# Five short-head attentions: scores over 128 rows, queries placed among zeros by DMA, and another place for a transposition

## The chip, the cores and the metric

One Trainium2 chip, and the program runs on one of its cores. The metric is the device time of one execution of the whole program in microseconds (us). Traces come from the hardware profiler; their times count from the first instruction.

## The reference, cut to what matters

The program is a decoder of four layers, each with three sublayers (a mixer or self-attention, a cross-attention, a feed-forward part), every one followed by `x = layernorm(x + sublayer(x))`, for x of shape 8 x 128 x 256. The change touches five of the twelve sublayers, those that are attentions with short heads: L0_xattn and L3_xattn (32 heads of 8), L1_xattn, L2_attn and L3_attn (16 heads of 16). Each computes, per batch b and head h,

```python
s = einsum('bhqd,bhkd->bhqk', q, k) * SCALE      # L2_attn masks the later keys
p = softmax(s, axis=-1)
o = einsum('bhqk,bhkd->bhqd', p, v)
```

L1_xattn does it twice, with one softmax over 112 keys and one over the 16 last.

## The kernel before, in words

`attend` runs the five stages, each in a block of its own after `project` (or the blocks of `two_part_attention`) has made QT and KT: queries and keys with the 256 head dimensions on the 128 partitions in two chunks, and tokens along the columns. A unit is 16 heads of a batch: with heads of 8 one chunk of one batch (16 units in a stage), with heads of 16 both chunks (8 units). The 128 partitions fall into four row groups of 32; a row group r holds 4 heads of 8 or 2 of 16.

Per unit u the engines do this:

- GpSimd (POOL), `score_operands` (L729 to L734): QR, a copy of the queries rounded for the matmul, and K1, the keys once for each head of a row group, zero outside that head's rows. `exponent_operands` (L737 to L741) makes Q1 in the same manner.
- TensorE (PE), `score` (L755 to L774): for row group r, scores of 4 heads, 128 queries by 512 columns: one matmul of 512 columns (heads of 8) or two of 256 that add up (heads of 16). It contracts over the 32 rows of the group. L2_attn adds a mask by a further matmul over 128 rows (L774). Two PSUM banks take turns: r = 0 and 2 write bank 1, r = 1 and 3 write bank 0.
- VectorE (DVE), `row_maximum` (L912 to L916): the negated maximum of each row; after r = 3, L932 and L933 split these limits into two bf16 pieces.
- PE, `turn_limits` (L777 to L779): the pieces are transposed into bank 0, ScalarE (ACT) copies them out (L874).
- PE, `exponent` (L781 to L793): the scores anew with keys along the partitions, four row groups side by side, each fp32 matmul as two instructions; L2_attn adds four mask matmuls over 128 rows (L793). `limit` (L795 to L802) adds the limits, 16 small matmuls over 32 rows. ACT then exponentiates all (L883).
- PE, `read` (L804 to L818): the values times the probabilities, 32 instructions that write 32 columns of the array each. ACT copies (L869), `turn_read` (L820 to L828) transposes, DVE divides (L898, L904).

The order on PE is written out by hand, for unit u: turn_limits(u), score(u+1, 0), score(u+1, 1), exponent(u), score(u+1, 2), limit(u), score(u+1, 3), turn_read(u-2), read(u-1). score(u+1, 1) overwrites bank 0 and so waits until ACT has copied the transposed limits; score 2 and 3 wait until the maxima of score 0 and 1 are taken. SyncE (SP) only loads one constant in this block (L722).

Of the kernel before, what the change touches and what calls it, by code (L numbers as in the profile page):

```python
# [18 lines left out]
F32 = mybir.dt.float32  # L19
# [9 lines left out]
P = 128  # L29
B = 8  # L30
D = 256
# [249 lines left out]
def joined(parts):  # L281
# [15 lines left out]
    "conv_ready", "conv_silu", "x_turned", "dtx_ready", "z_psum", "z_ready", "pair_ready", "decay_psum",  # L297
    "decays_ready", "cb_psum", "mixed_ready", "y_part", "y_copied", "square_ready", "gated_ready", "squares_summed",
    "sums_ready", "sums_used", "wq_ready", "wT_psum", "wT_ready", "spread_ready",
    "masked_ready", "limits_ready", "limitsT_psum", "limitsT_ready", "exponents_ready", "values_spread",  # L300
    "read_psum", "read_copied", "read_turned",
)

# [291 lines left out]
    return V[:, :, :heads * parts * (hd + 1)].rearrange("p b (h k n) -> p b h k n", h=heads, k=parts)  # L595


def project(p, QT, KT, V, rope, cross, scale, biased, heads):

    nc, s, bank = p.nc, p.s, p.bank  # L600
    kinds = []
    for name in ("wq", "wk"):
        for c in range(DC):
            for half in range(2):
                kinds.append((name, (c, half), "dve" if rope or biased else ("act", "dve")[half]))
                if rope:
                    kinds.append((name + "_swapped", (c, half), "dve"))
    kinds += [("wv", j, "dve" if biased else "act") for j in range(B // 2)]
    tiles = Tiles(p, kinds)
    with ExitStack() as ctx, nc.Block(no_gpsimd_drain=True) as block:  # L610
        turned = ctx.enter_context(nc.sbuf_tensor(f"turned_{p.sub}", [P, 2, 512], F32))
        hd = D // heads
        by_head = value_columns(V, heads, hd)
        values = lambda j: by_head[:, 2 * j:2 * j + 2, :, 0, :hd]
        of_head = lambda a: a.rearrange("p (b h n) -> p b h n", b=2, h=heads)

        @block.gpsimd
        def _(pool):
            nc.gpsimd.memset(by_head[:, :, :, 0, hd], 1.0)
            nc.gpsimd.memset(V[:, :, heads * (hd + 1):], 0.0)  # L620

        @block.sync
        def _(sync):
            p.load_next(sync)

        @block.tensor
        def _(pe):
            for n, (name, k, _) in enumerate(kinds):
                tiles.wait_bank_free(pe, n)
                src, chunks = (p.ctxT[:, :].rearrange("p (k t) -> p k t", k=1), 1) if cross and name[:2] != "wq" else (p.XT, DC)  # L630
                w = p.wc(name, chunks)
                if name == "wv":
                    for b in (2 * k, 2 * k + 1):
                        for i in range(chunks):
                            ins = nc.tensor.matmul(bank[n % 8][:, b % 2 * D:(b % 2 + 1) * D], src[:, i, b * P:(b + 1) * P],
                                                   w[:, i, :], start=(i == 0), stop=(i == chunks - 1))
                else:
                    c, half = k
                    for i in range(chunks):
                        ins = nc.tensor.matmul(bank[n % 8][:, :], w[:, i, c * P:(c + 1) * P],  # L640
                                               src[:, i, half * 512:(half + 1) * 512], start=(i == 0), stop=(i == chunks - 1))
                ins.then_inc(s.tile_ready.up(), 1)

        @block.scalar
        def _(act):
            for n, name, k in tiles.of("act"):
                act.wait_ge(s.tile_ready.sem, s.tile_ready.at(n))
                if name == "wv":
                    ins = nc.scalar.copy(values(k), of_head(bank[n % 8][:, :]))
                else:  # L650
                    dst = (QT if name == "wq" else KT)[:, k[0], k[1] * 512:(k[1] + 1) * 512]
                    ins = nc.scalar.mul(dst, bank[n % 8][:, :], scale if name == "wq" else 1.0)
                ins.then_inc(s.tile_out_act.up(), 1)

        @block.vector
        def _(dve):
            for n, name, k in tiles.of("dve"):
                dve.wait_ge(s.tile_ready.sem, s.tile_ready.at(n))
                if name == "wv":
                    for b in range(2):  # L660
                        bv = p.w("bv").rearrange("p (h n) -> p h n", h=heads)
                        ins = nc.vector.tensor_tensor(by_head[:, 2 * k + b, :, 0, :hd],
                                                      bank[n % 8][:, b * D:(b + 1) * D].rearrange("p (h n) -> p h n", h=heads), bv, ALU.add)
                    ins.then_inc(s.tile_out_dve.up(), 1)
                    continue
                half = slice(k[1] * 512, (k[1] + 1) * 512)
                dst = (QT if name[:2] == "wq" else KT)[:, k[0], half]
                times = scale if name[:2] == "wq" else 1.0
                if not rope:
                    b = p.w("b" + name[1])[:, k[0]:k[0] + 1] if biased else 0.0  # L670
                    ins = nc.vector.tensor_scalar(dst, bank[n % 8][:, :], b, times, ALU.add, ALU.mult)
                elif name in ("wq", "wk"):
                    ins = nc.vector.scalar_tensor_tensor(dst, bank[n % 8][:, :], times, p.cos[:, half], ALU.mult, ALU.mult)
                else:
                    part = turned[:, n // 2 % 2, :]
                    p.dve_chain.then(dve, nc.vector.scalar_tensor_tensor(part, bank[n % 8][:, :], times, p.sin[:, half],
                                                                         ALU.mult, ALU.mult))
                    ins = nc.vector.tensor_tensor(dst, dst, part, ALU.add)
                ins.then_inc(s.tile_out_dve.up(), 1)
    p.close()  # L680


def attend(p, QT, KT, V, O, heads, causal=False, parts=((0, P),), beside=None):

# [12 lines left out]
    with ExitStack() as ctx, nc.Block(no_gpsimd_drain=True) as block:  # L699
# [16 lines left out]
        score_bank = lambda r: scores[(r + 1) % 2]  # L716
        turned = scores[0].bitcast(BF16)[:, 0:P]
        group = lambda r: slice(32 * r, 32 * r + 32)

        @block.sync  # L720
        def _(sync):
            sync.dma_start(pick_bits[:, :], p.dram["pick"][:, (np_ - 1) * 4 * P:np_ * 4 * P]).then_inc(s.loaded.up(16), 16)  # L722

        @block.gpsimd
        def _(pool):
# [3 lines left out]
            def score_operands(u):  # L729
                b, c0 = u // per_b, (u % per_b) * span  # L730
                t = slice(b * P, (b + 1) * P)
                nc.gpsimd.tensor_copy(QR[:, b % 2, c0:c0 + span, :], QT[:, c0:c0 + span, t])
                for c in range(c0, c0 + span):
                    nc.gpsimd.tensor_tensor(K1[:, b % 2, c, :, :], KT[:, c:c + 1, t].broadcast_to([P, per_row, P]), spread_heads, ALU.mult  # L734
                                            ).then_inc(s.operands_ready.up(), 1)
# [19 lines left out]
        def _(pe):  # L755
            def score(u, r):
                b, c0 = u // per_b, (u % per_b) * span

                if r == 0:
                    pe.wait_ge(s.operands_ready.sem, s.operands_ready.at(b * DC + c0 + span - 1))  # L760
                    if u:
                        pe.wait_ge(s.negmax_ready.sem, s.negmax_ready.at(4 * (u - 1) + 2))
                elif r == 1:
                    if u:
                        pe.wait_ge(s.limitsT_ready.sem, s.limitsT_ready.at(u - 1))
                else:
                    pe.wait_ge(s.negmax_ready.sem, s.negmax_ready.at(4 * u + r - 2))
                n = per_row * P
                for k in range(span):
                    ins = nc.tensor.matmul(score_bank(r)[:, k * n:(k + 1) * n], QR[group(r), b % 2, c0 + k, :],  # L770
                                           K1[group(r), b % 2, c0 + k, :, :].rearrange("p h k -> p (h k)"), start=(k == 0),
                                           stop=(k == span - 1 and not causal))
                if causal:
                    ins = nc.tensor.matmul(score_bank(r)[:, :], p.c16("ident"), p.c16("after_row"), start=False, stop=True)  # L774
# [60 lines left out]
            pe.wait_ge(s.loaded.sem, s.loaded.at(15))  # L835
            for u in range(U + 2):
                more, here = u + 1 < U, u < U
                if here:
                    turn_limits(u)
                if more:  # L840
                    score(u + 1, 0)
                if u >= 2 and np_ == 2:
                    turn_read(u - 2)
                if more:
# [94 lines left out]
def attention_sublayer(p, heads, rope=False, cross=False, biased=False, causal=False):  # L939
    nc = p.nc  # L940
    with ExitStack() as ctx:
        sb = lambda name, shape, dt=F32: ctx.enter_context(nc.sbuf_tensor(f"{name}_{p.sub}", shape, dt))
        QT, KT, V = sb("QT", [P, DC, T]), sb("KT", [P, DC, T]), sb("V", [P, B, D + heads + 32])
        O = sb("O", [P, B, D])
        project(p, QT, KT, V, rope, cross, float((D // heads) ** -0.5), biased, heads)
        attend(p, QT, KT, V, O, heads, causal)
        epilogue(p, O=O, bias=p.w("bo") if rope or biased else None, last=p.last)


def two_part_attention(p):  # L950
# [5 lines left out]
    with ExitStack() as ctx:  # L956
        sb = lambda name, shape, dt=F32: ctx.enter_context(nc.sbuf_tensor(f"{name}_{p.sub}", shape, dt))
        QT, KT, V = sb("QT", [P, DC, T]), sb("KT", [P, DC, T]), sb("V", [P, B, 2 * (D + H) + 32])
        O = sb("O", [P, B, D])
        ternary = p.ternary  # L960
        with ExitStack() as inner:
            sb2 = lambda name, shape, dt=F32: inner.enter_context(nc.sbuf_tensor(name, shape, dt))
# [10 lines left out]
            with nc.Block(no_gpsimd_drain=True) as block:  # L973
# [5 lines left out]
                def _(pool):  # L979
                    pool.wait_ge(s.query_weights.sem, s.query_weights.at(0))  # L980
                    nc.gpsimd.memset(V[:, :, 2 * (D + H):], 0.0)
                    for k in range(2):
                        nc.gpsimd.tensor_copy(value_columns(V, H, hd, 2)[:, :, :, k, hd], p.c("part")[:, k:k + 1]
                                              .rearrange("p (o h) -> p o h", o=1).broadcast_to([P, B, H]))
# [165 lines left out]
                    pe.wait_ge(s.sums_ready.sem, s.sums_ready.at(0))  # L1150
                    nc.tensor.matmul(bank[0][:, 0:3], p.c("ones"), ternary.sums[:, :], start=True, stop=True).then_inc(s.spread_ready.up(), 1)
            p.close()
        attend(p, QT, KT, V, O, H, parts=((0, n_main), (n_main, P)), beside=ternary.round_part)
        epilogue(p, O=O, bias=p.w("bo"), last=p.last)


# [1972 lines left out]
```

## Time and profile before

| what | value |
| --- | --- |
| median of 3 runs | 1826.9 us (1826.01 to 1831.19) |
| the profiled execution: its own time, and its span | 1825.41 us, 1823.5 us |
| busy share of the span | PE 85%, PE weight loads 61%, DVE 72%, ACT 45%, POOL 25% |
| mean granted clock of TensorE | 0.925 |
| the five stages of `attend`, from the load of the constant to the last division | 606.0 to 680.8, 953.1 to 1020.3, 1114.6 to 1178.3, 1551.0 to 1593.9, 1636.6 to 1711.4 us |

The stages are L0_xattn, L1_xattn, L2_attn, L3_attn and L3_xattn in this order, 324 us of the span together. A weight load (PEld) and its matmul (PE) have a record each; the start of a load says when TensorE's queue came to that matmul, and it can wait there for a semaphore. In the timeline like neighbours are merged (x8), and the brackets tell how long the engine was idle before and what ended it.

### The profile page before, as it was taken

The page shows a single profiled execution, that of the slowest core. Times are in us where ns is not written, and L with a number is a line of the kernel's source. Part 1 is how long each engine was busy: PE and PEld are TensorE (multiplying, and loading weights), DVE is VectorE, ACT ScalarE, POOL GpSimd, SP SyncE. Part 2 cuts the span into 40 slices and gives each one's busy share as a digit, 9 for nine tenths or more (in the row PEclk, how much of TensorE's full clock was granted, in tenths as well). Part 3 has the DMA queues.
Part 4 walks back from the last instruction along what each step waited for, and adds up shares of the span by engine and source line. Part 5 has one row for each costly group of instructions (what it writes and reads, how often), then busy time and mean ns, then how long its engine had stood idle before and what let it go on. Part 6 is the DMA issues. An engine that isn't in the chain of part 4 may idle for free. (4 is left out here: it accounts for less than half of the span.)

```text
span 1823.5 us, 30128 instructions
## 1 busy us (share of the span) xinstructions
PE 1544.6 (85%) x11018; PEld 1117.9 (61%) x11070; DVE 1315.6 (72%) x2274; ACT 826.5 (45%) x1288; POOL 461.4 (25%) x531
## 2 busy tenths in 40 slices
PE   6899999999899998467788769989998759889863
PEld 5678888888796566122366535678775426646631
DVE  3199999999774765699788584457676853657697
ACT  3366677666523463444344321433334232526544
POOL 2233344433242440255215102310000000405200
PEclk9999999999899998678889989999999899999975
DMA  4000000000000000100010002010000330010000
GB/s 157 24 22 29 29 29 29 26 23 23 13 1 11 4 3 7 38 0 0 0 53 2 30 14 105 2 39 10 12 18 9 110 99 29 5 62 2 2 1 24
DMA packets 18150, 49.83 MB, mean 27 GB/s; under 512 B 2035, under 2 KB 8436, under 8 KB 16886
## 3 DMA queue, kind: packets, MB, share of 16 engines
q1 hardware_dynamic: 18038, 48.31, 7.7%
q8 instruction: 74, 1.21, 0.3%
q14 instruction: 38, 0.31, 0.1%
HBM read 47.26 MB, written 1.05 MB: 26 GB/s over the span
## 5 line engine op out<-in xcount | busy, mean ns | idle before, releaser
L2248 DVE SCALAR_TENSOR_TENSOR arena<-psum,arena 128x1016 f32<-128x1016 f32 (+2 forms) x240 | 303.3, 1264 | 34.6 <-ACT arena L2185 28.9
L915 DVE TENSOR_REDUCE limits<-psum 128x4 f32<-128x512 f32 (+2 forms) x256 | 147.9, 619 | 79.0 <-PE psum L770 48.7
L2094 PE MATMUL psum<-ssm_XT_hi,ssm_split 128*128 128x512 f32 x640 | 194.2, 405 | 11.3 <-POOL ssm_split L2053 5.7
L883 ACT ACTIVATE PT<-psum 128x1024 f32<-128x1024 f32 x112 | 108.6, 1021 | 106.4 <-PE psum L801 106.4
L2094 PEld LDWEIGHTS psum<-ssm_XT_hi,ssm_split 128*128 128x128 f32 x640 | 115.6, 191 | 36.7 <-POOL ssm_split L2053 8.9
L2185 ACT ACTIVATE arena<-psum,arena 128x1024 f32<-128x1024 f32 x80 | 89.1, 1114 | 106.0 <-PE psum L2094 104.6
L770 PE MATMUL psum<-K,QR 32*128 32x256 f32 (+1 forms) x320 | 113.0, 422 | 7.4 <-DVE limits L915 5.0
L2052 POOL TENSOR_TENSOR ssm_split<-arena,const 128x256 fp32r<-128x256 f32 x80 | 58.4, 730 | 197.9 <-PE psum L2094 195.1
L2094 PE MATMUL psum<-ssm_XT_lo,ssm_split 128*128 128x512 f32 x320 | 100.5, 395 | 0.0
L427 PE MATMUL psum<-const 128*128 128x512 bf16 x240 | 74.1, 420 | 19.0 <-PEq L610 5.0
L2939 POOL TENSOR_TENSOR fed<-dtx,b_all 128x1024 f32<-128x1024 f32 x16 | 67.3, 4207 | 83.6 <-DVE state L3016 51.6
L1341 ACT ACTIVATE probs_g<-psum,negmax_g 128x128 f32<-128x128 f32 x128 | 45.2, 365 | 86.1 <-PE psum L1298 58.7
L770 PEld LDWEIGHTS psum<-K,QR 32*128 32x128 f32 x320 | 53.1, 190 | 40.6 <-DVE limits L915 18.9
L3016 DVE TENSOR_TENSOR_SCAN state<-decay,fed 128x1024 f32<-128x1024 f32 x32 | 71.4, 2271 | 2.4 <-POOL fed L2939 2.4
L789 PE MATMUL psum<-Q,KT 32*128 32x256 f32 (+1 forms) x640 | 72.8, 504 | 0.4
L817 PE MATMUL psum<-PT,V 128*32 128x128 f32 x2048 | 70.7, 284 | 2.6 <-DVE O L909 2.6
L2952 PE MATMUL psum<-bc_parts,selector 96*128 96x512 bf16 x64 | 21.6, 468 | 60.2 <-DVE read L3024 40.0
L2960 PE MATMUL psum<-read,const 128*128 128x512 f32 x128 | 71.6, 712 | 0.9 <-DVE read L3024 0.9
L2194 ACT ACTIVATE ssm_bc<-arena 128x1024 f32<-128x1024 f32 x56 | 59.4, 1061 | 24.6 <-DVE arena L2248 24.0
L2094 PEld LDWEIGHTS psum<-ssm_XT_lo,ssm_split 128*128 128x128 f32 x320 | 60.6, 189 | 13.8
L741 POOL TENSOR_TENSOR Q<-QT,const 128x256 f32<-128x256 f32 (+1 forms) x80 | 61.6, 782 | 12.0 <-DVE pieces L933 12.0
L734 POOL TENSOR_TENSOR K<-KT,const 128x256 fp32r<-128x256 f32 (+1 forms) x80 | 63.6, 806 | 0.0
(484 smaller groups left out, 3700.0 us busy)
## 6 DMA issues: line engine op xcount, KB each, us to landing
expert_mask<-in_expert_masks SPq DMA_DIRECT2D x32, 256.0 KB, 2.8
arena<-in_ssm_in SPq DMA_DIRECT2D x16, 384.0 KB, 3.0
arena<-in_L_xattn SPq DMA_DIRECT2D x1, 5120.0 KB, 15.9
arena<-in_ssm_in SPq DMA_DIRECT2D x16, 256.0 KB, 3.0
arena<-in_L_ffn SPq DMA_DIRECT2D x1, 2592.0 KB, 9.1
arena<-in_L_xattn SPq DMA_DIRECT2D x2, 1280.0 KB, 9.2
arena<-in_L_ffn SPq DMA_DIRECT2D x1, 2176.0 KB, 9.0
ssm_gated<-in_ssm_z SPq DMA_DIRECT2D x4, 512.0 KB, 5.4
```

The source lines that it names most:

```text
L427: p.nc.tensor.matmul(bank[:, :], p.c16("ident"), p.c16("after_row"), start=True, stop=True)
L770: ins = nc.tensor.matmul(score_bank(r)[:, k * n:(k + 1) * n], QR[group(r), b % 2, c0 + k, :], K1[group(r), b % 2, c0 + k, :, :].rearrange( ...
L789: nc.tensor.matmul(exponents[r][:, k * n:(k + 1) * n], KT[group(r), c0 + k, b * P:(b + 1) * P], Q1[group(r), b % 2, c0 + k, :, :].rearrang ...
L817: ins = nc.tensor.matmul(raw_bank(k)[group(r), slot * P:(slot + 1) * P], V[:, b, at:at + 32], PT[:, u % 2, r, slot, :], start=True, stop=True)
L883: nc.scalar.activation(PT[:, u % 2, 2 * k:2 * k + 2, :, :].rearrange("p r h q -> p (r h q)"), p.psum[:, (2 + 2 * k) * 512:(4 + 2 * k) * 51 ...
L915: ins = nc.vector.tensor_reduce(limits[:, u % 2, r, :, k], score_bank(r)[:, :].rearrange("p (h k) -> p h k", h=4)[:, :, lo:hi], AX.X, ALU. ...
L2094: ins = nc.tensor.matmul(bank[tile_bank(r, tile) + half][:, :], w_part(tile, kw, c), x_part(kx, c, slice(half * 512, (half + 1) * 512)), s ...
L2185: nc.scalar.activation(conv[:, (r + tile) % 2, :], tile_psum(r, tile), ACT.Copy, scale=tap_now[:, r, tile, TAPS - 1:TAPS]).then_inc(s.tap_ ...
L2248: ins = nc.vector.scalar_tensor_tensor(out[:, :, ago:], product[:, :, :P - ago], tap, out[:, :, ago:], ALU.mult, ALU.add)
L2939: nc.gpsimd.tensor_tensor(fed[:, 0, :], dtx[:, 0, :], b_all[:, r, :], ALU.mult).then_inc(s.input_ready.up(trips), 1)
L2960: ins = nc.tensor.matmul(bank[2 * c + half][:, :], p.c("ident"), read[:, r, c, cols(half)], start=False, stop=False)
L3016: nc.vector.tensor_tensor_scan(state[:, c, :], decay[:, c, :], fed[:, c, :], 0.0, ALU.mult, ALU.add).then_inc(s.state_ready.up(trips), 1)
```

## The change

In all five stages a second array of queries, QRz, has four slots for each chunk, one for each row group; slot r holds the queries of row group r in their 32 partitions and zeros in the other 96. GpSimd clears it once per stage, ahead of `attend` (2,048 columns; in L1_xattn before its other copies). In `attend`, SP waits for the rounded queries of a unit and moves them with four DMAs, SBUF to SBUF, 32 partitions each, 512 bytes or twice 512 bytes per partition. From unit 1 on, each score matmul contracts over all 128 rows: QRz slot r against all of K1. Unit 0 stays with 32 rows. score(u, 0) also waits for the DMAs of its unit. And on PE score(u+1, 0) now stands ahead of turn_limits(u).

```diff
@@ project (and the same line in two_part_attention)
+            nc.gpsimd.memset(QRz[:, :, :, :, :].bitcast(F32), 0.0)
@@ attend
+            for u in range(1, U):
+                b, c0 = u // per_b, (u % per_b) * span
+                sync.wait_ge(s.queries_rounded.sem, s.queries_rounded.at(u))
+                for r in range(4):
+                    sync.dma_start(QRz[group(r), b % 2, c0:c0 + span, r, :].bitcast(F32), QR[group(r), b % 2, c0:c0 + span, :].bitcast(F32)).then_inc(queries_placed[u % 2].up(16), 16)
...
-                nc.gpsimd.tensor_copy(QR[:, b % 2, c0:c0 + span, :], QT[:, c0:c0 + span, t])
+                nc.gpsimd.tensor_copy(QR[:, b % 2, c0:c0 + span, :], QT[:, c0:c0 + span, t]
+                                      ).then_inc(s.queries_rounded.up(), 1)
...
+                        pe.wait_ge(queries_placed[u % 2].sem, queries_placed[u % 2].at(64 * ((u - 1) // 2) + 63))
                         pe.wait_ge(s.negmax_ready.sem, s.negmax_ready.at(4 * (u - 1) + 2))
...
+                rows = group(r) if u == 0 else slice(0, P)
                 for k in range(span):
-                    ins = nc.tensor.matmul(score_bank(r)[:, k * n:(k + 1) * n], QR[group(r), b % 2, c0 + k, :],
-                                           K1[group(r), b % 2, c0 + k, :, :].rearrange("p h k -> p (h k)"), start=(k == 0),
+                    query = QR[rows, b % 2, c0 + k, :] if u == 0 else QRz[:, b % 2, c0 + k, r, :]
+                    ins = nc.tensor.matmul(score_bank(r)[:, k * n:(k + 1) * n], query,
+                                           K1[rows, b % 2, c0 + k, :, :].rearrange("p h k -> p (h k)"), start=(k == 0),
                                            stop=(k == span - 1 and not causal))
...
+                if more:
+                    score(u + 1, 0)
                 if here:
                     turn_limits(u)
-                if more:
-                    score(u + 1, 0)
```

On PE, one unit of L0_xattn before (L779 turn_limits, L770 score, L789 exponent, L801 limit, L827 turn_read, L817 read):

```order
L779 MATMUL psum<-const,pieces 128x128
L770 MATMUL psum<-K_1,QR 128x512 x2
L789 MATMUL psum<-Q_1,KT 128x512 x4
L770 MATMUL psum<-K_1,QR 128x512
L801 MATMUL psum<-piecesT,pick 128x128 x16
L770 MATMUL psum<-K_1,QR 128x512
L827 MATMUL psum<-const,heads_read 128x128 x4
L817 MATMUL psum<-PT,V 32x128 x16
```

And the same unit in the changed kernel (the same six are L791, L782, L801, L813, L839, L829):

```order
L782 MATMUL psum<-K_1,QRz 128x512
L791 MATMUL psum<-const,pieces 128x128
L782 MATMUL psum<-K_1,QRz 128x512
L801 MATMUL psum<-Q_1,KT 128x512 x4
L782 MATMUL psum<-K_1,QRz 128x512
L813 MATMUL psum<-piecesT,pick 128x128 x16
L782 MATMUL psum<-K_1,QRz 128x512
L839 MATMUL psum<-const,heads_read 128x128 x4
L829 MATMUL psum<-PT,V 32x128 x16
```

Only the transposition has moved, behind the first score; what changes besides is which rows of the array a score takes, from QR (32 rows) to QRz (128).

On PE, a unit of L2_attn in the changed kernel, from the first score to the last (L786 the mask of a score, L805 the four masks of the exponents):

```order
L782 MATMUL psum<-K_6,QRz 128x256 x2
L786 MATMUL psum<-const 128x512
L791 MATMUL psum<-const,pieces 128x128
L782 MATMUL psum<-K_6,QRz 128x256 x2
L786 MATMUL psum<-const 128x512
L801 MATMUL psum<-Q_6,KT 128x256 x8
L805 MATMUL psum<-const 128x512 x4
L782 MATMUL psum<-K_6,QRz 128x256 x2
L786 MATMUL psum<-const 128x512
L813 MATMUL psum<-piecesT,pick 128x128 x16
```

Before, the transposition stood first here, and each pair of L782 was a pair over 32 rows between instructions over 128.

## Rows read from the trace of the kernel before

**Rows 1.** Busy time by stretch: us, then PE, PEld, DVE, ACT, POOL, PEclk, DMA share, GB/s.
```profile
622.00:640.00 18.00, 18.00 (x304) 12.57 (x300) 15.14 (x37) 12.12 (x18) 9.31 (x13) 1.00 0.01 3
614.00:622.00 8.00, 6.86 (x84) 4.54 (x86) 5.21 (x12) 4.28 (x7) 4.40 (x6) 0.79 0.01 2
```

**Rows 2.** Timeline, one unit of L0_xattn: start us, us, engine, line, operation.
```profile
652.55 0.10 PEld L779 LDWEIGHTS psum<-const,pieces 128*128 128x128 bf16 x1 [0.20 <-DVE pieces L933]
...
652.72 0.18 PEld L770 LDWEIGHTS psum<-K,QR 32*128 32x128 f32 x1
...
653.14 0.18 PEld L770 LDWEIGHTS psum<-K,QR 32*128 32x128 f32 x1 [0.24 <-ACT piecesT L874]
...
653.24 1.25 PE L789 MATMUL psum<-Q,KT 32*128 32x512 f32 x8
653.25 2.69 DVE L915 TENSOR_REDUCE limits<-psum 128x4 f32<-128x512 f32 x4 [0.46 <-PE psum L770]
...
653.99 0.18 PEld L770 LDWEIGHTS psum<-K,QR 32*128 32x128 f32 x1 [0.33 <-DVE limits L915]
...
654.59 0.18 PEld L770 LDWEIGHTS psum<-K,QR 32*128 32x128 f32 x1
...
655.01 0.66 PE L827 MATMUL psum<-const,heads_read 128*128 128x128 f32 x4
655.59 0.81 PEld L817 LDWEIGHTS psum<-PT,V 128*32 128x32 f32 x32 [0.17 <-issue]
...
656.19 0.18 DVE L933 TENSOR_TENSOR pieces<-limits,pieces 128x16 bf16<-128x16 f32 x1
...
656.61 0.10 PEld L779 LDWEIGHTS psum<-const,pieces 128*128 128x128 bf16 x1 [0.20 <-DVE pieces L933]
```

**Rows 3.** Timeline, one unit of L2_attn.
```profile
1148.78 0.10 PEld L779 LDWEIGHTS psum<-const,pieces 128*128 128x128 bf16 x1 [0.20 <-DVE pieces L933]
...
1150.12 0.39 PE L774 MATMUL psum<-const 128*128 128x512 bf16 x1
...
1150.43 0.74 PEld L789 LDWEIGHTS psum<-Q,KT 32*128 32x128 f32 x16 [0.23 <-issue]
...
1151.51 0.55 PEld L793 LDWEIGHTS psum<-const 128*128 128x128 bf16 x4 [0.33 <-issue]
1151.52 1.04 PE L793 MATMUL psum<-const 128*128 128x512 bf16 x4
...
1153.23 0.40 PE L801 MATMUL psum<-piecesT,pick 32*128 32x128 bf16 x16
...
1155.62 0.10 PEld L779 LDWEIGHTS psum<-const,pieces 128*128 128x128 bf16 x1 [0.20 <-DVE pieces L933]
```

**Rows 4.** Timeline of PE in L2_xattn: matmuls over 128 rows, one behind the other.
```profile
1268.89 0.64 PE L1277 MATMUL psum<-XT_hi_g,M_g 128*128 128x256 f32 x4
1269.37 0.40 PE L1277 MATMUL psum<-XT_lo_g,M_g 128*128 128x256 f32 x2
```

**Rows 5.** Timeline of DVE, the first two units of L2_attn: the limits are ready.
```profile
1121.41 0.18 DVE L933 TENSOR_TENSOR pieces<-limits,pieces 128x16 bf16<-128x16 f32 x1
...
1128.16 0.18 DVE L933 TENSOR_TENSOR pieces<-limits,pieces 128x16 bf16<-128x16 f32 x1
```

**Rows 6.** Timeline of L1_xattn: its last score of a unit.
```profile
989.40 0.29 PEld L770 LDWEIGHTS psum<-K,QR 32*128 32x128 f32 x2 [1.13 <-DVE limits L915]
```

**Rows 7.** DMA issues on SP: four in a row, and us to landing.
```profile
1413.13 1.75 SPq L2604 DMA_DIRECT2D expert_mask<-in_expert_masks  x4
...
w_stage<-in_L_ffn SPq DMA_DIRECT2D x12, 128.0 KB, 2.1
arena<-in_ssm_in SPq DMA_DIRECT2D x16, 256.0 KB, 3.0
```

**Rows 8.** Timeline of POOL: a copy of queries in L0_xattn, a clearing in L1_xattn.
```profile
607.46 0.29 POOL L732 CAST QR<-QT 128x128 fp32r<-128x128 f32 x1
...
918.85 0.84 POOL L986 MEMSET ctx_dca<- 128x896 f32 x1
```

More of the change, by code:

```diff
@@ L299 @@
     "sums_ready", "sums_used", "wq_ready", "wT_psum", "wT_ready", "spread_ready",
-    "masked_ready", "limits_ready", "limitsT_psum", "limitsT_ready", "exponents_ready", "values_spread",
+    "masked_ready", "queries_rounded", "queries_placed0", "queries_placed1", "limits_ready", "limitsT_psum", "limitsT_ready", "exponents_ready", "values_spread",
     "read_psum", "read_copied", "read_turned",
@@ L595, in value_columns, with project @@
     return V[:, :, :heads * parts * (hd + 1)].rearrange("p b (h k n) -> p b h k n", h=heads, k=parts)
-def project(p, QT, KT, V, rope, cross, scale, biased, heads):
+def project(p, QT, KT, V, QRz, rope, cross, scale, biased, heads):
     nc, s, bank = p.nc, p.s, p.bank
@@ L680, in project, with attend @@
     p.close()
-def attend(p, QT, KT, V, O, heads, causal=False, parts=((0, P),), beside=None):
+def attend(p, QT, KT, V, QRz, O, heads, causal=False, parts=((0, P),), beside=None):
     nc, s, bank = p.nc, p.s, p.bank
@@ L718, in attend @@
         group = lambda r: slice(32 * r, 32 * r + 32)
+        queries_placed = (s.queries_placed0, s.queries_placed1)
         @block.sync
@@ L944, in attention_sublayer @@
         O = sb("O", [P, B, D])
-        project(p, QT, KT, V, rope, cross, float((D // heads) ** -0.5), biased, heads)
-        attend(p, QT, KT, V, O, heads, causal)
+        QRz = sb("QRz", [P, 2, DC, 4, P], F32R)
+        project(p, QT, KT, V, QRz, rope, cross, float((D // heads) ** -0.5), biased, heads)
+        attend(p, QT, KT, V, QRz, O, heads, causal)
         epilogue(p, O=O, bias=p.w("bo") if rope or biased else None, last=p.last)
@@ L959, in two_part_attention @@
         O = sb("O", [P, B, D])
+        QRz = sb("QRz", [P, 2, DC, 4, P], F32R)
         ternary = p.ternary
@@ L981, in _ @@
                     nc.gpsimd.memset(V[:, :, 2 * (D + H):], 0.0)
+                    nc.gpsimd.memset(QRz[:, :, :, :, :].bitcast(F32), 0.0)
                     for k in range(2):
@@ L1152, in two_part_attention @@
             p.close()
-        attend(p, QT, KT, V, O, H, parts=((0, n_main), (n_main, P)), beside=ternary.round_part)
+        attend(p, QT, KT, V, QRz, O, H, parts=((0, n_main), (n_main, P)), beside=ternary.round_part)
         epilogue(p, O=O, bias=p.w("bo"), last=p.last)
```

## The prediction

> **What bounds the kernel now.** The five attention stages take 324 us of the span; outside them the change adds one clearing per stage. So I read only these stages: first busy time by stretch, then one unit instruction by instruction.
>
> In a steady stretch of L0_xattn [rows 1] TensorE is at full clock (1.00, that is 2.4 GHz), DVE is busy 15.14 of 18 us, and PE reads 18.00 of 18. PE's figure counts pipelined matmuls from start to modelled end, so it does not say where PE waits. The timeline of a unit does [rows 2]. From one transposition's load to the next (652.55 to 656.61) a unit takes 4.06 us. Within it PE waits 0.24 us for ACT's copy of the limits ahead of score 1 and 0.33 us for DVE's first maximum ahead of score 2; DVE waits 0.46 us for score 0. No engine is full: the unit is a loop. The second maximum releases score 3 (654.59); from there PE runs without a wait through turn_read (655.01), read (655.59) and the transposition (656.61) to the next score 0, on which DVE waits.
>
> Two things in these rows matter for the change. First, the limits are finished at 656.37 (656.19 plus 0.18), before PE comes to the transposition at 656.61: in the steady state the transposition waits for PE itself, not for its data. Second, the eight exponent instructions begin 0.10 us after score 1 (653.24 against 653.14), and score 1 runs beside them: it takes one row group, they take four.
>
> L2_attn is another case [rows 3]. Its unit takes 6.84 us (1148.78 to 1155.62), and PE changes between 32 and 128 rows all the time, because each score has a mask over 128 rows. Such a change is seen in the row of a mask: it starts at 1150.12, 512 columns pass in 0.217 us (four of L793 in 1.04 us, each 0.39 long: 0.65 over three), so it is through at 1150.34, and the next load, over 32 rows, comes at 1150.43. **A change of the rows costs about 0.10 us of empty array, and the next weights' load, some 0.11 us, is then not covered either.** Within one kind it is covered: in L2_xattn four matmuls of 256 columns over 128 rows start in 0.48 us, 0.12 each [rows 4].
>
> **The change part by part.**
>
> *Width of the scores, heads of 8.* A score over 128 rows streams no longer than one over 32: the 512 columns are the same. But nothing can run beside it, and it stands between parts that stay at 32 rows. Changes per unit before: read to transposition, transposition to score 0, score 3 to turn_read, turn_read to read, four. After: score 1 to exponents, exponents to score 2, score 2 to limit, limit to score 3, turn_read to read, read to score 0, six.
>
> I set up the new unit from the load of score 0, piece by piece. A lone score occupies 0.32 us: from score 3's load to turn_read is 0.42 us [rows 2], 0.10 of it the change. The transposition follows at 0.32. Score 1 still waits for ACT's copy of it, and that takes 0.59 us from the transposition's load (652.55 to 653.14): score 1 at 0.91. With 0.42 for it and the change, the exponents load at 1.33. They take 1.08 us up to the next load over 128 rows (1150.43 to 1151.51 in L2_attn, the same columns) [rows 3]: score 2 at 2.41, limit at 2.83. Limit's sixteen end after 0.40 us by the record [rows 3]; up to the next load I count 0.33 (bounds 0.29 and 0.40): score 3 at 3.16, turn_read at 3.48. That one took 0.58 us with its load in the open (655.01 to 655.59), now 0.53: read at 4.01, and 1.02 us later (655.59 to 656.61) the next score 0, at 5.03.
>
> So 5.03 us in place of 4.06, **+0.97 us a unit**. The maxima do not bound this: the fourth follows score 3 at 3.16 by 0.53 (652.72 to 653.25, load of a score to its maximum), takes 0.67 (a quarter of 2.69), and the limits are done some 0.5 later, at 4.86. Of the 16 units of L0_xattn and L3_xattn 15 carry the next unit's scores: 14.6 us; the first two have no reads yet and more room, so I take 14.0 each, 28.0 in both. L3_attn has two matmuls of 256 columns for one of 512, the same columns, and 7 such units: 6.5 us.
>
> *The place of the transposition.* It was 0.16 us ahead of score 0; now it is 0.32 behind. Score 0 comes 0.16 sooner, but score 1, which needs the transposition's result, now loads 0.91 after score 0's load, where it was 0.42 (652.72 to 653.14) [rows 2]. This is inside the sum above, and it is a loss of about a third of a microsecond there, because the wait that the new place avoids is not present in steady units.
>
> *L2_attn.* Here score and mask now go together. From score 0: 0.11 load, 0.12 and 0.12 for the two matmuls [rows 4], 0.217 for the mask, 0.55 with rounding; score 1 at 0.55 + 0.59 = 1.14; exponents at 1.79; their masks at 2.87, four of 0.217, to 3.75; score 2 and its mask without a change, 0.46, then 0.10: limit at 4.31; score 3 at 4.64, turn_read 5.19, read 5.72, next unit 6.74. Against 6.84 that is -0.10 for four units: changes fall from 12 to 6, but the wait for the copied limits gives most of it back. In the first three units there is no read, and one lasts 6.75 us (1121.41 to 1128.16) [rows 5]; the loop is then transposition to scores to maximum to limits, and the same pieces make it some 6.1. So 3 times 0.6 and 4 times 0.1: **-2.2 us**.
>
> *L1_xattn.* Its last score waits 1.13 us for DVE [rows 6], which has two maxima per score, the division and another layer's weights to do. PE's added pieces fall into that wait; the first two units, at lower clock, may not have it: between 0 and 1 us, I take +0.5.
>
> *DMAs.* Limits of unit u release POOL's copy of the queries of u+2 (0.29) [rows 8], then SP's four issues (1.75 in a row where the queue is full), and the last, issued at 1.3, lands 2.1 later for a small load, 3.0 for a larger [rows 7]: placed 3.8 us after the limits, 4.7 at worst. It is wanted one unit and 0.2 us later, after 5.2. So nothing, while the unit is 5 us long; were it still 4.06, the better end would be covered by 0.4 us and the worse not. At a stage's start the queries of unit 1 are placed 3.4 to 4.3 us after their copy ends (607.75 in L0_xattn), and score(1, 0) may wait for them; I take nothing and keep up to 1 us a stage for the range.
>
> *Clearing.* 896 columns took 0.84 us [rows 8], so 2,048 about 1.9, an estimate from that row. POOL has little else while PE and DVE project, so I take nothing; in L1_xattn copies stand behind it that PE's key tiles need, and if the query tiles ahead did not cover it, it would cost its 1.9 us once.
>
> Sum: 28.0 + 6.5 - 2.2 + 0.5 = **+32.8 us** on the profiled execution's own 1825.4 us, **1858 us**. That execution lies 1.5 us under the median, inside the runs' spread, so I add nothing for it.
>
> **A rule weighed.** The rows show 0.10 us of empty array at a change, and besides that the loss of what ran beside score 1. The Trainium skill, *TensorEngine Tiling (Array Packing)*, Key Properties, says that changing the tiling mode drains TensorE; the trace agrees, and the rule speaks against the change where the rest stays at 32 rows. Taken alone, as a count of changes, it gives the second rival below.
>
> **The rivals.**
>
> *Faster: the pieces hide in PE's waits.* PE waits 0.24 and 0.33 us a unit [rows 2], and if the added changes fall into these, only score 0's head start of 0.16 us is left: 37 units of 0.16 are 5.9 us, with L2_attn's 2.2, 1817 us. It decides at whether PE's own sum stays under 3.90 us. Against it: by the pieces the sum is 5.03, and the overlap of score 1 with the exponents is seen in the rows. 0.10.
>
> *Only the changes count, no wait moves.* Two more per unit at 0.10 + 0.11 us, 37 units: +15.5; L2_attn loses six, 7 units: -8.8. Together +6.7, 1832 us. For it: the second wait (0.33 us for DVE) could take up score 1's delay. Against it: after score 1 the exponents start 0.4 us later than beside it, and all behind is in series. 0.09.
>
> *The DMAs bind.* If issues with three-dimensional patterns take twice the 1.75 us, placing takes 3.5 - 0.9 + 3.0 + 0.4 = 6.0 us and a unit of the fast stages 5.8: 0.8 more for 37 units, 1888 us. 0.04.
>
> *The clock.* Between 614 and 622 us the granted clock is 0.79, that is partly at 1.2 GHz [rows 1], after units without reads. More empty array may bring more of that; a few us. 0.04.
>
> *The change doesn't do what it says*: that score 0 gets no head start in steady units is already in the forecast, since the limits are early [rows 2].
>
> **How the numbers follow.** The forecast as worked out has 0.73. Its own uncertainty is 0.97 by 0.3 either way, over 37 units 11 us: 1847 to 1869. The range goes down to 1831 to take in the count of changes, and up to 1871; outside are the faster rival, the DMAs and most of the clock, under 0.2. Faster and slower mean beyond 0.3%, 5.5 us, which is about what a measurement of this kernel can tell from no change. Faster 0.10, the faster rival; same 0.10, the count of changes and a little; slower 0.80.
>
> **What would show it.** In the profile after: a unit of L0_xattn of some 5.0 us and one of L2_attn of 6.6 to 6.8; the exponents' first load 0.4 us behind score 1's, score 2 waiting for them and not for DVE; score 1 waiting for piecesT; no wait of PE for a DMA after the first unit. The prediction is wrong if units of L0_xattn stay at or under 4.1 us, or if weight loads over 128 rows come without the gap behind those over 32.

## The result, and the profile after

The changed kernel takes 1860.4 us (median of 4 runs, 1856.8 to 1862.4) against 1827.1 us for the kernel before: 1.0174 times as long, 95% interval 1.016 to 1.0189. It is slower; the forecast was 1858 us. The profiled execution took 1858.8 us with a span of 1857.0 us, 33.5 us more than before.

All of that is in the five stages. Their lengths, from the load of the constant to the end of the last division, and the steady unit (from limits to limits), read from the two timelines in us:

| stage | before | after | difference | forecast | unit before | unit after |
| --- | --- | --- | --- | --- | --- | --- |
| L0_xattn | 74.8 | 89.4 | +14.6 | +14.0 | 4.06 | 5.07 |
| L1_xattn | 67.3 | 68.0 | +0.7 | +0.5 | 6.7 to 6.9 | 6.7 to 6.9 |
| L2_attn | 63.7 | 61.9 | -1.8 | -2.2 | 6.85 | 6.77 |
| L3_attn | 42.9 | 49.3 | +6.5 | +6.5 | 4.06 | 5.09 |
| L3_xattn | 74.8 | 88.8 | +14.0 | +14.0 | 4.06 | 5.07 |
| all five | 323.4 | 357.3 | +33.9 | +32.8 | | |

The timeline of the changed kernel shows one unit of L0_xattn on PE's weight loads, with SP's issues, then one of L2_attn, and the clearing in L1_xattn (start us, us, engine, line, operation; L782 score, L791 transposition, L801 exponents, L813 limit, L839 turn_read, L829 read, L786 and L805 masks):

```profile
641.99 0.19 PEld L782 LDWEIGHTS psum<-K,QRz 128*128 128x128 f32 x1 [0.20 <-issue]
...
642.16 2.41 SPq L730 DMA_DIRECT2D QRz<-QR  x4
642.33 0.10 PEld L791 LDWEIGHTS psum<-const,pieces 128*128 128x128 bf16 x1 [0.15 <-issue]
...
642.53 0.69 DVE L927 TENSOR_REDUCE limits<-psum 128x4 f32<-128x512 f32 x1 [0.27 <-PE psum L782]
642.92 0.19 PEld L782 LDWEIGHTS psum<-K,QRz 128*128 128x128 f32 x1 [0.49 <-ACT piecesT L886]
643.35 0.31 PEld L801 LDWEIGHTS psum<-Q,KT 32*128 32x128 f32 x8 [0.24 <-issue]
643.35 1.14 PE L801 MATMUL psum<-Q,KT 32*128 32x512 f32 x8
643.46 0.69 DVE L927 TENSOR_REDUCE limits<-psum 128x4 f32<-128x512 f32 x1 [0.23 <-PE psum L782]
...
644.42 0.19 PEld L782 LDWEIGHTS psum<-K,QRz 128*128 128x128 f32 x1 [0.76 <-DVE limits L927]
644.84 0.23 PEld L813 LDWEIGHTS psum<-piecesT,pick 32*128 32x128 bf16 x16 [0.24 <-issue]
645.18 0.19 PEld L782 LDWEIGHTS psum<-K,QRz 128*128 128x128 f32 x1
646.05 0.81 PEld L829 LDWEIGHTS psum<-PT,V 128*32 128x32 f32 x32 [0.17 <-issue]
647.06 0.19 PEld L782 LDWEIGHTS psum<-K,QRz 128*128 128x128 f32 x1 [0.20 <-issue]
...
933.86 1.80 POOL L996 MEMSET QRz<- 128x2048 f32 x1
...
1165.62 0.74 PEld L801 LDWEIGHTS psum<-Q,KT 32*128 32x128 f32 x16 [0.23 <-issue]
...
1170.58 0.30 PEld L782 LDWEIGHTS psum<-K,QRz 128*128 128x128 f32 x2 [0.20 <-issue]
1170.92 0.10 PEld L786 LDWEIGHTS psum<-const 128*128 128x128 bf16 x1
1170.94 0.10 PEld L791 LDWEIGHTS psum<-const,pieces 128*128 128x128 bf16 x1
1171.73 0.30 PEld L782 LDWEIGHTS psum<-K,QRz 128*128 128x128 f32 x2 [0.69 <-ACT piecesT L886]
...
1172.39 0.74 PEld L801 LDWEIGHTS psum<-Q,KT 32*128 32x128 f32 x16 [0.23 <-issue]
```

The unit of L0_xattn lasts from 641.99 to 647.06, 5.07 us, against 4.06 in [rows 2]. Score 1 waits 0.49 us for the copied limits. The exponents load 0.43 us behind score 1 (643.35 against 642.92) where they followed it by some 0.1 us. Score 2 loads 1.07 us behind them. The bracket there names DVE, and this is a label not to be believed: the first maximum ended at 643.22 (642.53 plus 0.69), so score 2's permission was there for more than a microsecond. What held it is PE's own array: the exponents over 32 rows last until 644.49 by their record (643.35 plus 1.14). In [rows 2] score 2, then over 32 rows itself, loaded beside them: at 653.99, while they lasted until 654.49. (A wait is put down to the last semaphore that came; where that engine had long been done, it was something else.)

In L2_attn score and mask go together now (1170.58, 1170.92, and the transposition's load at 1170.94), but score 1 waits 0.69 us for the copied limits. From exponents to exponents a unit takes 6.77 us, against 6.84 in [rows 3].

The list of what PE's score line waited for, and the DMA issues with KB and us to landing:

```profile
  ACT piecesT L886: 40.2, 92
  DVE limits L927: 35.5, 58
...
  DMA QRz<-QR: 4.0, 5
```

```profile
QRz<-QR SPq DMA_DIRECT2D x84, 32.0 KB, 1.9
QRz<-QR SPq DMA_DIRECT2D x120, 16.0 KB, 1.8
```

Five waits are put down to the DMAs, 4.0 us together. In the trace they stand ahead of score 0 of unit 1 in L0_xattn, L3_attn and L3_xattn and of unit 2 in L1_xattn and L3_attn; in L2_attn there is none. Three more scores 0, of units 3 or 4 (621.72, 988.64 and 1585.43), load 0.06 us behind the last landing of their DMAs under another label. After unit 4 no score waits for a DMA: in the steady unit above, the four that are issued from 642.16 on have landed by 645.78, and the score that reads them loads at 647.06, 1.28 us later.

### The profile page after: what moved, and what is told of

It is laid out like the page before. It is cut to its first block and busy times, and to the rows that moved or that the text cites. A ratio compares the mean times of both kernels' runs of the same rounds, so it can differ in the third digit from the quotient of the medians.

```text
span 1857.0 us, 30340 instructions
## 1 busy us (share of the span) xinstructions
PE 1559.9 (84%) x11018; PEld 1106.9 (60%) x11070; DVE 1323.4 (71%) x2274; ACT 827.1 (45%) x1288; POOL 470.3 (25%) x536
## 5 line engine op out<-in xcount | busy, mean ns | idle before, releaser
L927 DVE TENSOR_REDUCE limits<-psum 128x4 f32<-128x512 f32 (+2 forms) x256 | 155.2, 622 | 105.9 <-PE psum L782 78.1
L782 PE MATMUL psum<-K,QRz 128*128 128x256 f32 (+1 forms) x288 | 103.0, 405 | 24.6 <-ACT piecesT L886 16.3
L782 PEld LDWEIGHTS psum<-K,QRz 128*128 128x128 f32 x288 | 48.4, 188 | 77.4 <-DVE limits L927 29.3
L2954 POOL TENSOR_TENSOR fed<-dtx,b_all 128x1024 f32<-128x1024 f32 x16 | 67.3, 4207 | 83.5 <-DVE state L3031 51.6
L829 PE MATMUL psum<-PT,V 128*32 128x128 f32 x2048 | 67.5, 275 | 2.6 <-DVE O L921 2.6
L801 PE MATMUL psum<-Q,KT 32*128 32x256 f32 (+1 forms) x640 | 64.0, 496 | 0.3
```

What stands on the lines that cost most here:

```text
L801: nc.tensor.matmul(exponents[r][:, k * n:(k + 1) * n], KT[group(r), c0 + k, b * P:(b + 1) * P], Q1[group(r), b % 2, c0 + k, :, :].rearrang ...
L829: ins = nc.tensor.matmul(raw_bank(k)[group(r), slot * P:(slot + 1) * P], V[:, b, at:at + 32], PT[:, u % 2, r, slot, :], start=True, stop=True)
L927: ins = nc.vector.tensor_reduce(limits[:, u % 2, r, :, k], score_bank(r)[:, :].rearrange("p (h k) -> p h k", h=4)[:, :, lo:hi], AX.X, ALU. ...
L2954: nc.gpsimd.tensor_tensor(fed[:, 0, :], dtx[:, 0, :], b_all[:, r, :], ALU.mult).then_inc(s.input_ready.up(trips), 1)
```

## The experiments

Total times drift by a few us outside the five stages (1499.7 to 1506.7 us in the profiled executions), so the verdicts below rest on the units, which repeat to 0.02 us.

**1. The width alone.** The changed kernel with the old place of the transposition:

```diff
-                if more:
-                    score(u + 1, 0)
                 if here:
                     turn_limits(u)
+                if more:
+                    score(u + 1, 0)
```

> The changed kernel with the transposition ahead of score 0 again. Theory (a score over 128 rows drains the array and runs beside nothing, and the new place makes score 1 wait for the copied limits): a unit of L0_xattn takes 4.7 us (0.32 less than with the new place, since score 1 loads 0.59 after the unit's start and not 0.91), one of L2_attn 6.1; 16 us below the changed kernel, about 1845. Rival (only the number of row changes counts, 0.21 us each): still six changes a unit, so 5.07 us a unit and 1860.

Measured: 1848.1 us, ratio to the kernel before 1.0108 (1.0087 to 1.0128). Timeline of a unit of L0_xattn there:

```profile
641.39 0.10 PEld L791 LDWEIGHTS psum<-const,pieces 128*128 128x128 bf16 x1 [0.20 <-DVE pieces L945]
641.52 0.19 PEld L782 LDWEIGHTS psum<-K,QRz 128*128 128x128 f32 x1
641.98 0.19 PEld L782 LDWEIGHTS psum<-K,QRz 128*128 128x128 f32 x1 [0.27 <-ACT piecesT L886]
642.41 0.31 PEld L801 LDWEIGHTS psum<-Q,KT 32*128 32x128 f32 x8 [0.24 <-issue]
643.48 0.19 PEld L782 LDWEIGHTS psum<-K,QRz 128*128 128x128 f32 x1 [0.76 <-DVE limits L927]
```

Score 1 loads 0.59 us after the transposition, the exponents 0.43 later, score 2 1.07 after them: the same pieces as in the changed kernel, but the wait is shorter. Units take 4.73 to 4.74 us in L0_xattn, L3_attn and L3_xattn (but for one of 4.92) and 6.20 to 6.21 in L2_attn, whose stage falls to 59.2 us. So the width costs 0.67 us a unit in the three stages and gains 0.64 us where there is a mask; the new place costs 0.34 and 0.56 us on top. By the number of changes alone nothing should have moved between this kernel and the changed one.

**2. The place alone.** The kernel before with the two lines of experiment 1 the other way round.

> The kernel before with only score 0 moved ahead of the transposition; scores stay at 32 rows, no DMAs. Theory: score 1 waits for the copied limits and all behind it moves back: units of 4.4 to 4.6 us in the stages without a mask, 7.1 in L2_attn, about 1840. Rival (changes alone): one change more a unit, 4.27 us, 1835. Rival (the place is a gain that the width eats): 3.9 us, 1821.

Measured: 1845.4 us, ratio 1.0096 (1.0065 to 1.0127). Timeline, two units:

```profile
640.18 0.18 PEld L770 LDWEIGHTS psum<-K,QR 32*128 32x128 f32 x1 [0.20 <-issue]
640.61 0.10 PEld L779 LDWEIGHTS psum<-const,pieces 128*128 128x128 bf16 x1 [0.24 <-issue]
641.27 0.45 PEld L789 LDWEIGHTS psum<-Q,KT 32*128 32x128 f32 x8
...
644.56 0.18 PEld L770 LDWEIGHTS psum<-K,QR 32*128 32x128 f32 x1 [0.20 <-issue]
```

4.38 us a unit (640.18 to 644.56), 0.32 more than before, and 7.17 in L2_attn. The exponents load 1.09 us after score 0, against some 0.5 before (in [rows 2] their first matmul starts at 653.24, score 0's load at 652.72). The unit is just under what was expected (4.4 to 4.6), the total 5 us above it: in the profiled execution 3.7 us came in L1_xattn and 3.9 outside the five stages. The new place is a loss by itself; the rival that it is a gain which the width eats is out.

**3 and 4. Which scores pay for the width.** The old place, and the width for two of four scores, once the outer pair, (0, 3), and once the inner, (1, 2):

```diff
-                rows = group(r) if u == 0 else slice(0, P)
+                wide = u > 0 and r in (0, 3)
+                rows = slice(0, P) if wide else group(r)
...
-                    query = QR[rows, b % 2, c0 + k, :] if u == 0 else QRz[:, b % 2, c0 + k, r, :]
+                    query = QRz[:, b % 2, c0 + k, r, :] if wide else QR[rows, b % 2, c0 + k, :]
```

> The old place, and only scores 0 and 3 over 128 rows (those that stand next to other work over 128 rows and beside no exponents); scores 1 and 2 stay at 32. Theory: nothing lost in the stages without a mask, 4.0 to 4.15 us a unit, and L2_attn at 6.6: about 1826. Rival (changes alone): four changes as before, the same here, L2_attn 6.4. A rival by which the width itself or the DMAs cost: half of the change's loss, 1843.

> The old place, and only scores 1 and 2 over 128 rows (those that ran beside the exponents and the limits). Theory: nearly all of the loss of the width is here: 4.6 to 4.75 us a unit without a mask, L2_attn 6.2: about 1847. Rival (changes alone): eight changes a unit, 4.9 us, 1852. Rival by width or DMAs: half of the loss, as with scores 0 and 3.

Measured with scores 1 and 2: 1862.6 us, ratio 1.0177 (1.016 to 1.0194), 15 us above what was expected in total; but the steady unit is 4.74 to 4.75 us, and 6.28 in L2_attn, as expected. A unit of it:

```profile
654.05 0.10 PEld L792 LDWEIGHTS psum<-const,pieces 128*128 128x128 bf16 x1 [0.20 <-issue]
...
654.64 0.19 PEld L783 LDWEIGHTS psum<-K,QRz 128*128 128x128 f32 x1 [0.24 <-ACT piecesT L887]
655.07 0.31 PEld L802 LDWEIGHTS psum<-Q,KT 32*128 32x128 f32 x8 [0.24 <-issue]
656.14 0.19 PEld L783 LDWEIGHTS psum<-K,QRz 128*128 128x128 f32 x1 [0.76 <-DVE limits L928]
...
658.79 0.10 PEld L792 LDWEIGHTS psum<-const,pieces 128*128 128x128 bf16 x1 [0.20 <-issue]
```

4.74 us, what experiment 1 takes with all four. With scores 0 and 3 alone steady units take 4.10 us. So the inner pair carries 0.69 us and the outer 0.04, and changes as such are not the price: this kernel has eight a unit, experiment 1 has six, and they take the same time. The rest of the excess in experiment 4 is, but for 4 us outside the five stages, mostly in units near the start of a stage (6.5 us in L0_xattn, 7.8 in L2_attn, 6.1 in L3_xattn, 7.0 and 6.9 in L1_xattn), where the clock was at its lower level for 6.8, 3.4, 3.4 and 23.9 us.

Experiment 3 did miss: 1837.0 us, ratio 1.0043 (1.003 to 1.0057), not the 1826 expected. Between units of 4.10 us stand others of 4.3 to 5.4 (L2_attn takes 6.67). What its scores waited for, in the list of the score line, then the keys in the same list before, and the weight loads of a long unit:

```profile
  DVE limits L928: 22.0, 48
  POOL K L743: 18.6, 19
...
  POOL K L734: 4.4, 7
...
652.89 0.10 PEld L792 LDWEIGHTS psum<-const,pieces 128*128 128x128 bf16 x1 [0.20 <-DVE pieces L946]
654.15 0.19 PEld L783 LDWEIGHTS psum<-K,QRz 128*128 128x128 f32 x1 [1.17 <-POOL K L743]
```

Seven of the 19 waits, 4.4 us, are there before the change too. The other twelve are six waits of score 0, each listed for the weight load and again for the matmul: 7.4 us by the loads. POOL's keys are only the label, which the same scores share with the DMAs: the keys of the unit at 654.15 were made by 649.92. The last of its DMAs was issued at 650.76 and landed at 654.10, 3.3 us later where the median is 1.9, and all six scores load 0.06 us behind such a late landing (2.9 to 3.6 us after the issue). The profiled execution took 1847.2 us, the longest of ten (1833.3 to 1847.2), so it shows what a long unit waits for, and not how many such units a usual run has.

**5. The outer pair without DMAs.** To tell the clock from the DMAs in experiment 3, all rows of QR are contracted in place of QRz (the scores for the maxima are then sums over the row groups), without the DMAs and the waits on them (those lines are taken out and not shown here).

```diff
-                    query = QRz[:, b % 2, c0 + k, r, :] if wide else QR[rows, b % 2, c0 + k, :]
+                    query = QR[rows, b % 2, c0 + k, :] if wide else QR[rows, b % 2, c0 + k, :]
```

> The run with only scores 0 and 3 over 128 rows, without its DMAs and the waits on them; the contraction takes all rows of QR as in the run without placing, so the output is not the reference's. Theory: the units of 5.1 to 5.4 us there are waits for late DMAs, which a unit of 4.1 us no longer covers; without them all steady units take 4.10 us and the total is within 0.3% of the kernel before. Rival (the long units come from the clock or from row changes): they stay.

Measured: 1828.4 us, ratio 1.0009 (0.9999 to 1.0019); all steady units take 4.10 to 4.12 us, the long ones among them are gone. (One of 5.2 us in L0_xattn and one of 8.1 in L2_attn stay near the start, where the clock fell.) So they were late DMAs, some 6 us in all: experiment 3 lies 8.0 us above the kernel before as measured beside it, this one 1.6; the plain difference, 8.5 us, is between two chips. The usual placing, 4.0 us from the limits to the last landing, just fits a unit of 4.1 us (landed at 648.48, score 0 at 648.79); one whose last DMA lands after 3.3 us does not. The changed kernel covers both in steady units because it is slower.

**6. The change without DMAs.** The same edit on the changed kernel, for all four scores.

> The changed kernel without its DMAs and the waits on them: all four row groups of QR are contracted with K1, so that the scores for the maxima are sums over four row groups and the output is not the reference's. Theory: the DMAs are covered in steady units and cost only at the first unit of each stage, together 4 us: steady units 5.07 as in the changed kernel, total 4 us below it. Rival (the DMAs set the pace or slow the engines' memory): steady units 4.1 to 4.7.

Measured: 1862.3 us, ratio 1.0188 (1.0172 to 1.0203). Steady units stay at 5.07, so the DMAs do not set the pace and do not slow the steady units. The 4 us did not come: in L0_xattn, L3_attn and L3_xattn the wait at the first unit is gone (4.57 to 4.59 us where it was 5.41 to 5.51), but the unit behind it now takes 6.0 to 6.6 us. That wait is also a price of the new place: in experiment 1, with the same DMAs and the transposition ahead of the score that waits for them, that unit takes 4.63 us. Busy time by stretch over the first 20 us of L0_xattn (us, PE, PEld, DVE, ACT, POOL, PEclk, DMA share, GB/s), here

```profile
609.00:629.00 20.00, 17.95 (x121) 7.61 (x121) 10.47 (x20) 6.37 (x9) 10.65 (x15) 0.83 0.02 7
```

and in the changed kernel over the first 20 us, and over the stretch of [rows 1]:

```profile
606.00:626.00 20.00, 16.48 (x149) 7.41 (x154) 11.72 (x22) 7.34 (x11) 10.63 (x15) 1.00 0.08 21
...
614.00:622.00 8.00, 6.34 (x84) 2.98 (x80) 4.85 (x11) 4.07 (x5) 2.88 (x5) 1.00 0.06 14
```

PEclk is 0.83 without the DMAs, that is partly 1.2 GHz, and 1.00 with them. Why the clock held there in the changed kernel and not here was not settled.

**7. The width where it gains.** Scores over 128 rows in L2_attn alone, at the old place; the other stages as before. The edit in `score`, in part:

```diff
+                wide = causal and u > 0 and r in range(4)
+                rows = slice(0, P) if wide else group(r)
```

> The old place, and scores over 128 rows in L2_attn alone; the other four stages as in the kernel before, without DMAs and clearing. Theory: there the scores stand between masks over 128 rows, so width takes changes away: L2_attn 59.2 us as in the run with the old place, 4.5 us less than before, all else as before: 0.25% below the kernel before, and so the fastest of all. Rival (the gain there came from the clock or from the neighbours): within 1 us of before.

Measured: 1824.9 us, ratio 0.999 (0.9981 to 0.9999). L2_attn takes 59.2 us, 4.5 less, with units of 6.20, as expected; L3_attn and L3_xattn, whose code is that of the kernel before, took 1.1 and 1.2 us more in the profiled execution, with single units of 5.0 and 5.7 us near their starts, where the lower clock lasted 6.8 us and not 3.4. It is the fastest kernel of the study, by 0.1%, barely clear of no change, and not by the 0.25% that the stage alone gives.

## Why the prediction held, step by step

*What bounds a unit.* A loop through PE with overlap, not a full engine: shown. Removing the overlap of scores 1 and 2 lengthens the unit by 0.69 us at once (experiment 4), and of the outer scores hardly (experiments 3 and 5).

*The width, +0.97 us a unit with the new place.* Measured 1.01 (4.06 to 5.07). Its pieces are seen one by one: 0.93 from score 0 to score 1 (forecast 0.91), 0.43 to the exponents (0.42), 1.07 to score 2 (1.08), 0.42 to limit (0.42), 0.34 to score 3 (0.33), 0.87 to read (0.85), 1.01 to the next unit (1.02).

*The place.* Forecast as a loss of a third of a microsecond that no wait in steady units repays: 0.34 us on top of the width, 0.32 without it (experiments 1 and 2).

*L1_xattn.* +0.5 us forecast, +0.7 measured; its steady units are as long as before.

*L2_attn.* -2.2 us forecast, -1.8 measured: the first three units gained 0.56, 0.64 and 0.35 us, where 0.6 each was taken. Its two parts are larger than their sum shows: -4.5 us by the width (experiments 1 and 7), and 2.6 us given back by the place.

*The DMAs.* Covered in steady units, as forecast, with the price differently made up: four issues took 2.41 us, not 1.75, and landing 1.8 to 1.9, not 2.1. The wait of the first unit was a step that missed. It was left at nothing, with up to 1 us a stage for the range, and it cost 0.8 to 0.9 us in each of three stages (5.42 us against the 4.59 of experiment 6). The sign "no wait of PE for a DMA after the first unit" did not hold either: units 2 to 4 have such waits in three stages. Clearing: 1.80 us for an estimated 1.9, hidden (the time outside the five stages did not grow, 1499.7 us against 1500.1).

*The rule on changes of the tiling mode.* The exponents, over other rows, load 0.43 us behind score 1 (643.35), where the transposition, over the same rows, loads 0.34 behind score 0 (642.33): some 0.09 us of empty array at the change. The Trainium skill, *TensorEngine Tiling (Array Packing)*, Key Properties, has such a change drain TensorE. The trace agrees. Counted as a price per change it does not carry where scores ran beside exponents: six and eight changes a unit gave 4.73 and 4.74 us, against 4.06 with four. In L2_attn, where a mask over 128 rows stands behind every score, it nearly does: two, four and six changes fewer (experiments 3, 4 and 1) gave units of 6.67, 6.28 and 6.21 us against 6.85, that is 0.09 to 0.14 us a change, about half of the 0.21 that the rival took. What counts most is which streams the drain keeps apart.

*Where another step missed: the clock.* "More empty array may bring more of that" was wrong in sign here. The half-clock stretch of [rows 1] (0.79) is absent in the changed kernel (1.00), and with it the long third unit (4.74 us before in L0_xattn). It came back when the DMAs' wait was taken out (experiment 6), so the first units were not worked out well: they paid for a DMA wait that I took as nothing and gained a clock that I feared for. Where the clock did fall, in experiment 6, the two units behind the first took 1.2 to 2.4 us a stage more than in the changed kernel. So that the stages agree with the forecast to 0.6 us is in part luck: two misses of opposite sign in the first units. The steady units, which make up most of the sum, agree on their own (1.01 us for 0.97).

## What to carry to other kernels

Before widening a matmul to fill the array, look at what runs beside it: four narrow row groups that overlap other work can be worth more than one wide pass, and in these runs the wide pass paid only between neighbours of its own width (0.64 us a unit gained beside masks, 0.67 lost beside exponents). Before moving an instruction ahead of a wait, check in the steady state that the wait is there and who needs the one that is pushed back. And a transfer that hides in a slow version may surface in a faster one: the same DMAs cost nothing in steady units of 5.07 us and some 6 us in all where units take 4.10.

## What the hardware showed that was not expected

Four small SBUF-to-SBUF DMAs of 16 KB took SP 2.41 us to issue, 0.6 us each, longer than each of the four in [rows 7] (1.75 us together), which move 256 KB each. Most landed 1.8 to 1.9 us after their issue, but some took up to 3.9 (experiment 1). And single units near a stage's start move by some 2 us with the clock's lower level from kernel to kernel (in L0_xattn 4.56 us in the changed kernel, 6.61 in experiment 6), which is more than most of the effects that were measured here: only steady units tell kernels like these apart.
